# Attention of a four-layer kernel: operand loads, row maxima and first rows at other places in the order

## The chip, the cores and the metric

One core of a Trainium2 chip. The metric is the device time of one execution in microseconds (us), the median of several runs; lower is better.

## The reference

Four layers in a row on x of 1024 tokens by 256 features, each as `x = x + layernorm(layer(layernorm(x)))`:

1. attention with 16 heads of 16 features, no mask, all 1024 tokens attending to all, projections with bias and a low-rank addition;
2. two rounds of a mixture of 8 experts (6 routed, 2 shared);
3. attention with rotary embedding, 16 query heads over 4 key/value heads, causal;
4. a mixture of 8 experts with top-p weights.

The attention cores are what this case is about:

```python
scores = jnp.einsum('bhqd,bhkd->bhqk', q, k) * SCALE
attn = jax.nn.softmax(scores, axis=-1)
out = jnp.einsum('bhqk,bhkd->bhqd', attn, v)
```

with `SCALE = 0.25`; in the third layer (one sequence of 1024 tokens here) the scores above the diagonal are set to minus infinity first.

## The kernel before, in words

The five engines run one after the other a list of stages, each engine with its own instruction stream, tied by semaphores. Both attentions come from the function `attention` (from line 676), called in line 1019 for the first (`att0`) and in line 1616 for the second (`att1`, causal).

**Units, tiles and steps.** A unit is one pair of heads (8 pairs) with one half of the queries (512), 16 units in the order pairs 0 to 7 for the first half, then for the second. A unit needs two kinds of products. *Score tiles*: 128 queries by up to 512 keys for both heads (L794, and L799 adds the causal mask on the diagonal), from which VectorE takes row maxima (`mx`, L918); when a unit's last tile is reduced, `nmd` (L924) holds minus its maxima. *Steps*: 128 keys by 512 queries, transposed (L825), whose exponentials ScalarE takes (`pt`, L884), and which the value product uses two or three steps later (L843). The maxima enter the second kind as additional rows of q: GpSimd splits them in a high and a low part (`nmp`, L744, L746, function `split_max`), TensorE transposes them (L806, `max_rows`), ScalarE evacuates them (`nmt`, L874), and GpSimd sends them by DMA into rows of `q_t` (L752, `place_max`). The first step of unit u waits for that DMA (`s_nmR`). In the first attention a unit has 8 tiles and 8 steps; in the second 4 and 4 in the first half, 8 and 8 in the second.

**The order** is a list `ring`, sorted by due step: tiles, rows items (the transposed maxima) and out items (the transposed outputs of a finished unit). A tile of unit u is due `lead` = 9 steps before the first step of u, and each tile at least one step before the next one. The rows item is due `rows_off` steps after the unit's last tile. Steps before 0 only work off the ring. Ring items share two slots of PSUM banks, so each item waits until the item before the last one is read (`slot_free`): a tile for VectorE's maximum, a rows item for ScalarE. In every step TensorE does in this order: the step's transposed scores, the ring items due, the value product of two (`att0`) or three (`att1`) steps before.

**Operands.** The projections give high and low parts in `parts0`, `parts1`. SyncE stores them to scratch in device memory (L574), in items of some head pairs, and GpSimd loads them from there in another arrangement into `q_t` and `k_t` (L580, `load_rows`). First attention: items 0 to 9 alternate k and q for the pairs 0, 1, 2-3, 4-5, 6-7 (q the first 512 queries only); items 10 and 11 are q of the second half. The semaphores are used in turn by four items, so that SyncE stores item n only when item n - 4 is loaded. The table `LOAD0_AT` (L589) says after which unit's `place_max` GpSimd issues which loads; key -1 is before the attention's first work on GpSimd. Each load waits for its stores. Second attention: five items (k and q pairs 0-1, q pairs 2-7, each of the first half; k and q of the second half), table `LOAD1_AT` (L1471). The score tiles of a unit wait for the items of its pair (`operands0`, `operands1`).

**Around it.** `between` (L286) makes TensorE run a given number of dummy matmuls (L293): 14 before the first attention, 30 before the second. `Project1` projects and rotates q, k of the third layer in six pieces: VectorE multiplies (`rot`, L1544, L1545), GpSimd adds (`qf`, L1526), ScalarE makes the high part (L1515), VectorE the low part (L1535), and after the last of them VectorE writes `vaug` (L1551), for which TensorE waits before the second attention.

Of the kernel before, what the change touches and what calls it, by code (L numbers as in the profile page):

```python
# [15 lines left out]


# [1 line left out]

# [1 line left out]

# [12 lines left out]
NT = T // P  # L34
HALF = 512
# [7 lines left out]
ROW = 64  # L43
# [12 lines left out]
def program(nc, a, out):  # L56
    ctx = ExitStack()
    with ctx:
        ctx.enter_context(nc.sbuf_tensor("arena", [P, ARENA], mybir.dt.uint8))
        build(nc, a, out, ctx)  # L60


def build(nc, a, out, ctx):
# [4 lines left out]
    def sb(name, shape, dt, at):  # L68
        size = int(np.prod(shape[1:])) * (2 if dt == BF16 else 4)
        assert at % 32 == 0 and at + size <= ARENA, (name, at, size)  # L70
        return nc.alloc_sbuf_tensor_at(name, shape, dt, offset=base + at)
# [11 lines left out]
    q0_t = sb("q0_t", [P, PAIRS, T], F32R, C_)  # L83
    k0_t = sb("k0_t", [P, PAIRS, T], F32R, D_)
    q1_t = sb("q1_t", [P, PAIRS, T], F32R, C_)
    k1_t = sb("k1_t", [P, 2, T], F32R, 68 * K)
# [105 lines left out]
    def sem(name):  # L192
        assert name not in sems, name
        sems[name] = ctx.enter_context(nc.semaphore(name))
        return sems[name]

    class Stage:
# [6 lines left out]
        @staticmethod  # L204
        def gpsimd(pool):
            pass
# [13 lines left out]
    stages = []  # L220
    scr_q = nc.dram_tensor("scr_q", [2, P, SLOTS + 1, T], F32).ap()
    scr_k = nc.dram_tensor("scr_k", [2, P, SLOTS + 1, T], F32).ap()
    scr_k1 = nc.dram_tensor("scr_k1", [64, SLOTS + 1, T], F32).ap()
# [62 lines left out]
    def between(count, bank, free):  # L286

        class Between(Stage):
            @staticmethod
            def tensor(pe):  # L290
                free(pe)
                for _ in range(count):
                    pe.matmul(PS[:, bank, :], sel[:, 0, :], sel[:, 0:4, :].rearrange("p e t -> p (e t)"),  # L293
                              start=True, stop=True)
        return Between
# [267 lines left out]
    s_vaug0 = sem("v0_ready")  # L563
# [14 lines left out]
    def load_rows(eng, dst, par, c0, c1, cols, scr, s_done):  # L578

        eng.dma_start(dst[ROW * par:ROW * par + ROW, c0:c1, cols],  # L580
                      scr[HD * c0:HD * c1, :, cols].rearrange("(p d) s t -> (d s) p t", d=HD)).then_inc(s_done, 16)
# [4 lines left out]
        for par in range(2):  # L586
            load_rows(pool, (q0_t, k0_t)[op], par, p0, p1, slice(HALF * h0, HALF * h1), (scr_q, scr_k)[op][par], s_in0[n % 4])

    LOAD0_AT = {-1: (0, 1, 2, 3), 0: (4, 5), 2: (6, 7), 4: (8, 9), 5: (10,), 6: (11,)}  # L589

    def loads0(pool, v):
        for n in LOAD0_AT.get(v, ()):
            if n == 0:
                pool.wait_ge(s_pad, 48)
            load0(pool, n)
# [77 lines left out]

    def attention(tag, causal, q_t, k_t, operands, loads, v_ready, extra_pool, lead, rows_off, pv_lag):
        shared = k_t.shape[1] == 2
        units = [(p, qh) for qh in range(2) for p in range(PAIRS)]
        NU = len(units)
        steps, tstart = [], []  # L680
# [6 lines left out]
        tiles, send = [], []  # L687
# [5 lines left out]
            send.append(len(tiles))  # L693
        n_kh = [1 if causal and qh == 0 else 2 for p, qh in units]

        due = [0] * len(tiles)
        later = NS
        for i in reversed(range(len(tiles))):
            due[i] = later = min(tstart[tiles[i][0]] - lead, later - 1)
        ring = [(due[i], 1, "scores", i) for i in range(len(tiles))]  # L700
        rows_at = [due[send[u] - 1] + rows_off for u in range(NU)]
        ring += [(rows_at[u], 2, "rows", u) for u in range(NU)]
        out_at = [tstart[u + 1] + pv_lag + 1 for u in range(NU)]
        ring += [(out_at[u], 0, "out", u) for u in range(NU)]
# [311 lines left out]
                pool.dma_start(stage[:], a["w_f0"][:, 2048:5120]).then_inc(s_wf_ld[1], 16)  # L1016

    F0_SPLIT = 20
    att0 = attention("att0", False, q0_t, k0_t, operands0, loads0, lambda pe: pe.wait_ge(s_vaug0, NT), split_f0, 9, 3, 2)
    stages.append(att0)  # L1020
    out0 = out_projection("out0", att0, lambda pe: pe.wait_ge(s_wlo, 4), bo_st)
    stages.append(out0)
# [442 lines left out]
    s_vaug1 = sem("v1_ready")  # L1465
    s_a1c = sem("attn1_constants")
    items1 = [("k", 0, 4, 0), ("q", 0, 2, 0), ("q", 2, 8, 0), ("k", 0, 4, 1), ("q", 0, 8, 1)]
    s_st1 = [sem(f"qk1_stored{n}") for n in range(len(items1))]
    s_in1 = [sem(f"qk1_in{n}") for n in range(len(items1))]

    LOAD1_AT = {-1: (0, 1, 2), 0: (3, 4)}  # L1471

    def loads1(pool, v):
        for n in LOAD1_AT.get(v, ()):
            op, p0, p1, hf = items1[n]
            cols = slice(HALF * hf, HALF * hf + HALF)
            pool.wait_ge(s_st1[n], 32 if op == "k" else 64)
            for par in range(2):
                if op == "k":
                    load_rows(pool, k1_t, par, 0, 2, cols, scr_k1[ROW // 2 * par:ROW // 2 * par + ROW // 2], s_in1[n])  # L1480
                else:
                    load_rows(pool, q1_t, par, p0, p1, cols, scr_q[par], s_in1[n])

    def operands1(pe, u):
        for n, (op, p0, p1, hf) in enumerate(items1):
# [3 lines left out]
    class Project1(Stage):  # L1489
# [28 lines left out]
        @staticmethod  # L1518
        def gpsimd(pool):
            pool.wait_ge(post_f0.x, NT)  # L1520
            pool.memset(vaug[:], 1.0).then_inc(s_a1c, 1)
            for n in range(len(units1)):
                pool.wait_ge(s_sin, n + 1)
                if n >= 2:
                    pool.wait_ge(s_qk1l, n - 1)
                pool.tensor_tensor(qf[:, n % 2, :], rot[:, n % 2, 0, :], rot[:, n % 2, 1, :], ALU.add)\  # L1526
                    .then_inc(s_qf1, 1)

        @staticmethod
        def vector(dve):  # L1530
# [81 lines left out]
            split_lo(pool, n // 3, n % 3)  # L1612

    stages.append(Project1)
    stages.append(between(30, 0, lambda pe: None))
    att1 = attention("att1", True, q1_t, k1_t, operands1, loads1, lambda pe: pe.wait_ge(s_vaug1, 1), early_experts, 9, 4, 3)
    stages.append(att1)
    out1 = out_projection("out1", att1, lambda pe: pe.wait_ge(s_a1, len(a1_chunks)), None)
    stages.append(out1)
# [340 lines left out]
```

## Time and profile before

| | |
|---|---|
| time, median of 3 runs | 938.48 us (936.87 to 939.82) |
| the profiled execution's own time | 936.39 us |
| its span | 934.6 us |
| TensorE matmul busy | 858.7 us (92%) |
| VectorE busy | 585.7 us (63%) |
| ScalarE busy | 467.0 us (50%) |
| GpSimd busy | 366.7 us (39%) |
| row maxima on VectorE (L918) | 246.6 us in 224 instructions |
| exponentials on ScalarE (L884) | 222.9 us in 448 |

How to read the profile: PE is TensorE, DVE VectorE, ACT ScalarE, POOL GpSimd, SP SyncE; a q behind the name is the engine's own queue of issues. A timeline row is: start and length in us, engine, line, operation, what is written <- what is read, shapes, count of merged instructions, and in brackets how long the engine was idle before and what ended it. Times count from the start of the span. PE rows of L825 are steps, L794 score tiles; a row x2 is one for each head of the pair. A row length of merged instructions covers all of them. PEclk is the granted TensorE clock as a share of 2.4 GHz.

### The profile page before, as it was taken

The numbers are of one execution on the slowest core, as the hardware profiler recorded it, in microseconds if no ns is written. First come the engines' busy times: TensorE is split into PE (matmuls) and PEld (weight loads), VectorE is DVE, ScalarE is ACT, GpSimd is POOL, SyncE is SP. The second block draws the span as 40 slices with busy tenths as digits, with TensorE's granted clock in tenths as the row PEclk, the third lists the DMA queues.
The fourth block names the chain that finished last, engine by engine and source line by source line (L and its number), as shares of the span: only waits on it lengthen the run. The fifth ranks groups of instructions, "written<-read, shape, count | busy, mean of one in ns | idle before, by whom it ended". The sixth has DMA issues, their size and how long they took to land.

```text
span 934.6 us, 14152 instructions
## 1 busy us (share of the span) xinstructions
PE 858.7 (92%) x5211; PEld 560.1 (60%) x5211; DVE 585.7 (63%) x892; ACT 467.0 (50%) x904; POOL 366.7 (39%) x452
## 2 busy tenths in 40 slices
PE   7868899999898999998989999988999999999994
PEld 5623333333376777776834444357788888888883
DVE  5677889997175777756466777627544444445444
ACT  4116768888746456443125676755424333333423
POOL 3111112440035563524534355512236556555622
PEclk9959999999999999999969999998999999999998
DMA  7785541200001100000692100000110111010001
GB/s 238 165 174 102 105 85 54 70 2 1 2 1 48 45 2 1 1 1 0 183 212 85 55 2 2 3 2 1 68 68 1 68 67 57 12 68 1 1 0 46
DMA packets 22185, 49.04 MB, mean 52 GB/s; under 512 B 5252, under 2 KB 9540, under 8 KB 20836
## 3 DMA queue, kind: packets, MB, share of 16 engines
q0 software_dynamic: 11040, 31.27, 13.4%
q1 hardware_dynamic: 10932, 16.79, 6.9%
q8 instruction: 42, 0.69, 0.3%
q14 instruction: 27, 0.22, 0.1%
q10 hardware_dynamic: 144, 0.07, 0.0%
HBM read 36.58 MB, written 13.63 MB: 54 GB/s over the span
## 4 chain that ended last, share of the span: by engine, by line
PE 52%; DVE 7%; ACT 5%; issue 3%; POOL 1%; ACTq 0%; DVEq 0%; POOLq 0%
PE PS L554 36%; PE PS L843 4%; PE PS L825 4%; PE PS L794 2%; ACT pt L884 2%; DVE stats L332 1%; DVE f_g L1332 1%; PE PS L799 1%; PE PS L293 1%; ACT g_hi L1240 1%; DVE h_lo L1343 1%; PE PS L813 1%; DVE mx L918 1%; PE PS L1146 1%; POOL rstd L346 1%
## 5 line engine op out<-in xcount | busy, mean ns | idle before, releaser
L918 DVE TENSOR_REDUCE mx<-PS 128x2 f32<-128x1024 f32 (+1 forms) x224 | 246.6, 1109 | 53.2 <-PE PS L794 28.5
L884 ACT ACTIVATE pt<-PS 128x512 f32<-128x512 f32 x448 | 222.9, 549 | 91.7 <-PE PS L825 91.6
L1819 DVE TENSOR_TENSOR m_glo<-m_g,m_ghi 128x512 fp32r<-128x512 f32 x64 | 82.5, 1290 | 127.7 <-ACT m_ghi L1799 127.7
L843 PE MATMUL PS<-pt,vaug 128*32 128x256 f32 (+1 forms) x1664 | 141.2, 389 | 1.7 <-ACT o_t L893 0.9
L1835 POOL TENSOR_TENSOR m_sw<-m_s,wb 128x512 f32<-128x512 f32 x64 | 82.7, 1292 | 136.2 <-ACT m_s L1665 112.3
L1665 ACT ACTIVATE m_s<-PS 128x512 f32<-128x512 f32 x64 | 38.3, 598 | 166.5 <-PE PS L554 166.5
L794 PE MATMUL PS<-k_t,q_t 64*128 64x512 f32 (+1 forms) x448 | 98.6, 436 | 21.5 <-DMA q_t<-scr_q 11.5
L825 PE MATMUL PS<-q_t,k_t 64*128 64x512 f32 x448 | 109.5, 484 | 6.7 <-ACT pt L884 6.0
L825 PEld LDWEIGHTS PS<-q_t,k_t 64*128 64x128 f32 x448 | 43.6, 189 | 100.7 <-ACT pt L884 85.3
L554 PE MATMUL PS<-xhi,w_hi 128*128 128x512 f32 x256 | 101.0, 395 | 0.0
L554 PE MATMUL PS<-xlo,w_hi 128*128 128x512 f32 x256 | 100.6, 393 | 0.0
L554 PE MATMUL PS<-xhi,w_lo 128*128 128x512 f32 x256 | 100.6, 393 | 0.0
L843 PEld LDWEIGHTS PS<-pt,vaug 128*32 128x32 f32 x1664 | 35.8, 109 | 60.3 <-ACT pt L884 37.7
L794 PEld LDWEIGHTS PS<-k_t,q_t 64*128 64x128 f32 x448 | 46.6, 203 | 37.7 <-issue 20.8
L1593 POOL TENSOR_TENSOR w_lo<-stage,w_hi 128x1024 fp32r<-128x1024 f32 x24 | 61.8, 2574 | 3.6 <-ACT w_hi L1586 3.1
L752 POOL DMA_DIRECT2D q_t<-nmt x32 | 19.5, 610 | 108.1 <-ACT nmt L874 108.1
L1372 POOL TENSOR_TENSOR f_sw<-f_s,wb 128x512 f32<-128x512 f32 x24 | 31.9, 1328 | 65.0 <-ACT wb L1216 32.9
L554 PEld LDWEIGHTS PS<-xhi,w_hi 128*128 128x128 f32 x256 | 48.8, 190 | 10.4 <-DVE m_g L1815 0.4
L554 PEld LDWEIGHTS PS<-xhi,w_lo 128*128 128x128 f32 x256 | 48.8, 190 | 10.2
L554 PEld LDWEIGHTS PS<-xlo,w_hi 128*128 128x128 f32 x256 | 48.6, 190 | 10.4
L554 PE MATMUL PS<-m_ghi,w_hi 128*128 128x512 f32 x128 | 50.1, 391 | 0.2 <-DVE m_glo L1819 0.2
L554 PE MATMUL PS<-m_glo,w_hi 128*128 128x512 f32 x128 | 49.8, 389 | 0.0
(240 smaller groups left out, 1487.2 us busy)
## 6 DMA issues: line engine op xcount, KB each, us to landing
stage<-in_w_f POOLq DMA_DIRECT2D x7, 1536.0 KB, 7.1
k_t<-scr_k POOLq DMA_DIRECT2D x6, 512.0 KB, 5.8
stage<-in_w_f POOLq DMA_DIRECT2D x6, 512.0 KB, 3.8
k_t<-scr_k POOLq DMA_DIRECT2D x8, 256.0 KB, 5.2
scr_k<-parts SPq DMA_DIRECT2D x8, 256.0 KB, 3.4
q_t<-scr_q POOLq DMA_DIRECT2D x8, 256.0 KB, 7.4
q_t<-scr_q POOLq DMA_DIRECT2D x4, 512.0 KB, 6.5
q_t<-scr_q POOLq DMA_DIRECT2D x2, 1024.0 KB, 10.9
```

Of the source, the lines that this page charges most:

```text
L554: m = pe.matmul(ps, w(c), x(c), start=start and k == 0, stop=stop and k == n - 1)
L752: pool.dma_start(q_t[SLOTS:SLOTS + 97:32, p, HALF * qh:HALF * qh + HALF], nmt[:, v % 2, :])\
L794: m = pe.matmul(PS[:, 2 * (n % 2) + par, 0:w], q_t[rows, p, HALF * qh + P * qt:HALF * qh + P * qt + P], k_t[rows, keys_of(p), HALF * kh:HA ...
L825: m = pe.matmul(PS[:, 4 + (2 * s + par) % 3, q0:HALF], k_t[rows, keys_of(p), P * kt:P * kt + P], q_t[rows, p, HALF * qh + q0:HALF * qh + H ...
L843: m = pe.matmul(PS[32 * j:32 * j + 32, 7, lo - 256 * half:256], vaug[:, kt, w:w + 32], pt[:, s % 4, par, lo:hi], start=kt == 0, stop=s + 1 ...
L884: act.activation(pt[:, s % 4, par, q0:HALF], PS[:, 4 + (2 * s + par) % 3, q0:HALF], ACT.Exp, scale=0.25).then_inc(s_e, 1)
L918: dve.tensor_reduce(mx[:, u % 4, qt:qt + 5:4, kh], PS[:, 2 * (n % 2):2 * (n % 2) + 2, 0:w], AX.X, ALU.max).then_inc(s_max, 1)
L1372: pool.tensor_tensor(f_sw[:, j % 2, :], f_s[:, j % 2, :], wb0[:, q % 2, n - 2, :], ALU.mult)\
L1593: pool.tensor_tensor(w1[e % 2][1][:, piece, :], raw1[e % 2][:, c], w1[e % 2][0][:, piece, :].bitcast(F32), ALU.subtract).then_inc(s_w1l, 1)
L1665: act.activation(m_s[:, k % 3, :], PS[:, 4 + k % 2, :], ACT.Silu).then_inc(s_f1s, 1)
L1819: dve.tensor_tensor(m_glo[:, k % 3, :], m_g[:, k % 2, :], m_ghi[:, k % 3, :].bitcast(F32), ALU.subtract)\
L1835: pool.tensor_tensor(m_sw[:, k % 3, :], m_s[:, k % 3, :], wb1[:, e, HALF * (r // I1):HALF * (r // I1) + HALF], ALU.mult).then_inc(s_f1p, 1)
```

## The change

```diff
-    LOAD0_AT = {-1: (0, 1, 2, 3), 0: (4, 5), 2: (6, 7), 4: (8, 9), 5: (10,), 6: (11,)}
+    LOAD0_AT = {-1: (0, 1, 2, 3, 4, 5), 1: (6, 7), 3: (8, 9), 4: (10,), 5: (11,)}
...
-    def attention(tag, causal, q_t, k_t, operands, loads, v_ready, extra_pool, lead, rows_off, pv_lag):
+    def attention(tag, causal, q_t, k_t, operands, loads, v_ready, extra_pool, lead, first_lead, rows_off, pv_lag):
...
+        def ahead(u):
+
+            return min(lead, first_lead + (tstart[u] - tstart[1]) // 4) if u else lead
+
         due = [0] * len(tiles)
         later = NS
         for i in reversed(range(len(tiles))):
-            due[i] = later = min(tstart[tiles[i][0]] - lead, later - 1)
+            u = tiles[i][0]
+            due[i] = later = min(tstart[u] - ahead(u), later - (1 if ahead(u) == lead else 0.75))
         ring = [(due[i], 1, "scores", i) for i in range(len(tiles))]
-        rows_at = [due[send[u] - 1] + rows_off for u in range(NU)]
+        rows_at = [ceil(due[send[u] - 1]) + (rows_off if u and ahead(u) > 6 else 1) for u in range(NU)]
...
-    att0 = attention("att0", False, q0_t, k0_t, operands0, loads0, lambda pe: pe.wait_ge(s_vaug0, NT), split_f0, 9, 3, 2)
+    att0 = attention("att0", False, q0_t, k0_t, operands0, loads0, lambda pe: pe.wait_ge(s_vaug0, NT), split_f0, 9, 5, 3, 2)
...
-    LOAD1_AT = {-1: (0, 1, 2), 0: (3, 4)}
+    LOAD1_AT = {-1: (2,), 2: (3, 4)}
+
+    def load1(pool, n):
+        op, p0, p1, hf = items1[n]
+        cols = slice(HALF * hf, HALF * hf + HALF)
+        pool.wait_ge(s_st1[n], 32 if op == "k" else 64)
...
     def loads1(pool, v):
         for n in LOAD1_AT.get(v, ()):
...
+            load1(pool, n)
...
                 pool.tensor_tensor(qf[:, n % 2, :], rot[:, n % 2, 0, :], rot[:, n % 2, 1, :], ALU.add)\
                     .then_inc(s_qf1, 1)
+                if n == 3:
+                    load1(pool, 0)
+                    load1(pool, 1)
...
-    stages.append(between(30, 0, lambda pe: None))
-    att1 = attention("att1", True, q1_t, k1_t, operands1, loads1, lambda pe: pe.wait_ge(s_vaug1, 1), early_experts, 9, 4, 3)
+    stages.append(between(15, 0, lambda pe: None))
+    att1 = attention("att1", True, q1_t, k1_t, operands1, loads1, lambda pe: pe.wait_ge(s_vaug1, 1), early_experts, 9, 4, 4, 3)
```

`load1` is the body that `loads1` had. The new schedule, worked out from this code: in the first attention unit 1 is due 5 steps ahead of its first step, unit 2 7 and all from unit 3 on 9, with tiles of units 1 and 2 0.75 of a step apart; 13 tiles and unit 0's rows item precede step 0 (16 and one before), and the tiles in steps 0 to 8 are 12 (9 before). Unit 0's rows item comes right behind its last tile (three tiles later before). In the second attention the leads are 4, 5, 6, 7, 8 for units 1 to 5 and 9 from unit 6 on; 13 tiles and two rows items precede step 0 (16 and three before).

## Rows read from the trace of the kernel before

**Rows 1.** Waits, whole span: who waited for whom, us in total, times, longest

```profile
PE PS L794 <- DMA q_t<-scr_q: 11.5, 4, 4.4
```

**Rows 2.** Timeline of VectorE, first attention

```profile
41.21 9.14 DVE L918 TENSOR_REDUCE mx<-PS 128x2 f32<-128x1024 f32 x8 [3.96 <-PE PS L794]
50.39 0.17 DVE L924 TENSOR_REDUCE nmd<-mx 128x8 f32<-128x16 f32 x1
...
76.48 0.17 DVE L924 TENSOR_REDUCE nmd<-mx 128x8 f32<-128x16 f32 x1
...
130.31 0.17 DVE L924 TENSOR_REDUCE nmd<-mx 128x8 f32<-128x16 f32 x1
...
168.39 6.20 DVE L918 TENSOR_REDUCE mx<-PS 128x2 f32<-128x1024 f32 x5
...
229.94 0.17 DVE L924 TENSOR_REDUCE nmd<-mx 128x8 f32<-128x16 f32 x1
```

**Rows 3.** VectorE in two stretches: stretch, its length, busy, granted clock, DMA share, GB/s

```profile
50.56:76.48 25.92, 19.01 (x17) 0.61 0.64 123
130.48:141.31 10.83, 10.13 (x11) 1.00 0.59 97
```

**Rows 4.** Timeline of TensorE, first attention

```profile
58.98 0.63 PE L825 MATMUL PS<-q_t,k_t 64*128 64x512 f32 x2
63.97 0.80 PE L794 MATMUL PS<-k_t,q_t 64*128 64x512 f32 x2 [4.36 <-DMA q_t<-scr_q]
...
70.70 0.50 PE L825 MATMUL PS<-q_t,k_t 64*128 64x512 f32 x2
...
91.64 0.80 PE L825 MATMUL PS<-q_t,k_t 64*128 64x512 f32 x2
...
93.80 0.79 PE L825 MATMUL PS<-q_t,k_t 64*128 64x512 f32 x2
```

**Rows 5.** Timelines of GpSimd and of SyncE's queue, first attention

```profile
54.50 1.21 POOL L580 DMA_DIRECT2D k_t<-scr_k  x2
...
41.87 3.45 SPq L574 DMA_DIRECT2D scr_q<-parts  x4
...
48.50 3.03 SPq L574 DMA_DIRECT2D scr_q<-parts  x4
```

**Rows 6.** Page, DMA issues: count, size of each, median us to landing

```profile
q_t<-scr_q POOLq DMA_DIRECT2D x8, 256.0 KB, 7.4
...
q_t<-nmt POOLq DMA_DIRECT2D x32, 8.0 KB, 1.8
```

**Rows 7.** Timeline of GpSimd, second attention: loads of items 3 and 4

```profile
476.16 1.22 POOL L580 DMA_DIRECT2D k_t<-scr_k  x2
477.34 1.41 POOL L580 DMA_DIRECT2D q_t<-scr_q  x2
```

**Rows 8.** Tile nmt, 480 to 482: landing of the maxima sent at 480.7

```profile
L752 POOL DMA_DIRECT2D q_t<-nmt x1: 642/642/642, 480.7 to 480.7; - x1
...
DMA to landing us min/median/max: 10.2/10.2/10.2
```

**Rows 9.** Timeline of TensorE, second attention

```profile
459.68 8.69 PE L293 MATMUL PS<-sel 96*128 96x512 f32 x30
...
481.82 0.58 PE L794 MATMUL PS<-k_t,q_t 64*128 64x256 f32 x2
...
485.04 0.79 PE L825 MATMUL PS<-q_t,k_t 64*128 64x512 f32 x2
```

**Rows 10.** Stretches: length, busy by engine, clock, DMA; first L293 alone, then all

```profile
463.30:468.40 5.10, 5.07 (x22) 3.82 (x21) 1.00 1.10 341
...
496.00:510.00 14.00, 13.07 (x117) 6.00 (x115) 9.11 (x16) 8.70 (x25) 7.31 (x21) 1.00 0.27 78
```

**Rows 11.** Timeline of GpSimd, the fifth rotary sum

```profile
453.19 1.67 POOL L1526 TENSOR_TENSOR qf<-rot 128x512 f32<-128x512 f32 x1 [1.10 <-DVE rot L1545]
```

**Rows 12.** Tile parts, 453.2 to 454: landing of the last stores of item 1

```profile
DMA to landing us min/median/max: 2.0/2.2/2.3
```

**Rows 13.** Tile q_t, 458.8 to 460.1: landing of item 1's loads

```profile
DMA to landing us min/median/max: 6.5/7.5/8.5
```

**Rows 14.** Tile parts, 459.3 to 465: landing of item 4's stores

```profile
DMA to landing us min/median/max: 8.7/10.4/11.1
```

More of the change, by code:

```diff
@@ L18 @@
 from contextlib import ExitStack
+from math import ceil
 import numpy as np
@@ L1469, in build @@
     s_in1 = [sem(f"qk1_in{n}") for n in range(len(items1))]
-    LOAD1_AT = {-1: (0, 1, 2), 0: (3, 4)}
+    LOAD1_AT = {-1: (2,), 2: (3, 4)}
[3 more added lines that the diff above has]
+        pool.wait_ge(s_st1[n], 32 if op == "k" else 64)
+        for par in range(2):
+            if op == "k":
+                load_rows(pool, k1_t, par, 0, 2, cols, scr_k1[ROW // 2 * par:ROW // 2 * par + ROW // 2], s_in1[n])
+            else:
+                load_rows(pool, q1_t, par, p0, p1, cols, scr_q[par], s_in1[n])
     def loads1(pool, v):
         for n in LOAD1_AT.get(v, ()):
[L1475 to L1482, printed above, removed]
+            load1(pool, n)
     def operands1(pe, u):
```

## The prediction

> **What bounds the kernel now.** The totals average stages with different limits and say nothing about the two attention stages that the change touches, so I began with the waits: TensorE stood four times for a transfer of q from the scratch copy, 11.5 us in all, once for 4.4 us [rows 1]. Next I read VectorE's timeline in the first attention. It takes one row maximum per score tile, in order, and closes each unit (a pair of heads by 512 queries) with one small reduction into `nmd`, so these reductions are a clock for the stage. The reader should see three distances between them: the nine units from 130.31 to 229.94 took 99.6 us, 11.07 each; the four from 76.48 to 130.31 took 53.8, which is 9.6 us more than four such units; the two from 50.39 to 76.48 took 26.1 [rows 2]. In the undisturbed part five tiles take 6.20 us, 1.24 each [rows 2], and VectorE is busy 10.13 of 10.83 us of a unit [rows 3]: **VectorE's row maxima set the pace**, one tile and one step per 1.24 us.
>
> The holes are loads that come late. Unit 2's scores are first wanted in step 0, right behind the matmuls at 58.98; GpSimd issues items 4 and 5 from 54.50 on, after it has sent unit 0's maxima [rows 5], and TensorE goes on at 63.97 after 4.36 us of waiting [rows 4]. Units 4 and 6 have the same hole, and lose 9.6 / 2 = 4.8 us each. After a hole TensorE runs at the 1.2 GHz level: the steps at 91.64 and 93.80, with matmul pairs of 0.80 us, are 2.16 us apart, and a pair is back at 0.50 in the step of 70.70 [rows 4].
>
> **The change, part by part.**
>
> *Items 6 to 9 (units 4 to 7) one unit earlier.* They are issued in steps 4 and 19, behind the maxima of units 1 and 3, where steps 11 and 27 did it. From first issue to use a group took 63.97 - 54.50 = 9.5 us [rows 4, 5], less than one unit; issued one unit (11 us) earlier, data that came 4.8 us late is 6 us early. The stores that feed items 6 and 7 are all issued by 51.5 [rows 5], ahead of step 4. Gain **9.6 us**. Items 10 and 11 move too; nothing waits long for them today: 0. The issues themselves (about 0.6 us each) hide in GpSimd's idle time between two units' maxima; without that cover they would cost 2.4 us a group.
>
> *Items 4 and 5 ahead of the attention.* GpSimd now waits for their stores (item 5: issued from 41.87 to 45.3 [rows 5], in memory some 4 us later, about 49) and ends issuing near 50.5, just when unit 0's maxima are there (50.56 [rows 2]): 0 to 0.5 us. The hole at 60 goes, but unit 0's row of maxima, 8 KB, now stands behind up to 1.5 MB of loads in GpSimd's queue. Such a transfer usually lands in 1.8 us [rows 6]; the one issued at 480.7, behind loads issued until 478.7 [rows 7], took 10.2 [rows 8]. The Trainium skill (DMA: Bandwidth & Descriptors, section "Queues, rings and completion order") states it as a rule: each DMA engine takes descriptors in ring order, and an increment lands only after every earlier write of that engine. By that rule the first rows land with item 5, and the trace agrees.
>
> *Shorter first lead, first rows at once.* Today 16 tiles and one rows item precede step 0; then 13 and one. The three tiles aren't saved: VectorE sets the pace, and they come back in steps 0 to 8, with 12 tiles where 9 were. What counts is VectorE's idle time up to unit 2's `nmd`. Before: 25.92 - 19.01 = 6.9 us [rows 3]. After, in three terms. TensorE waits for unit 0's split and transposes it before it makes the next tile: 1.75 us, from the chain `nmd` 0.17, two GpSimd instructions, transpose, and the 0.8 us that a tile needs at the low clock. Step 0 waits for the first rows: issued at 52.1, behind item 5, whose load is issued about 49.5 and takes the 7.4 us of its kind [rows 6], they land near 57.3. With nothing ahead they would be there at 53.9, and step 0 would go at 56.5, behind tile 12; at worst 52.1 + 10.2 = 62.3. I take 57.3, as item 5 alone is mostly left by then; VectorE idles 0.85. Steps 0 to 3 run at the low clock, as now, 1.9 us of gaps. Sum 4.5, gain 6.9 - 4.5 = **2.4 us** (bounds: 2.6 lost with the rows at 62.3, 5 gained if TensorE keeps VectorE fed).
>
> *Second attention: 15 fillers fewer.* The 30 dummy matmuls run from 459.68 to 468.3 [rows 9]; the last 22 of them take 5.10 us, 0.232 each, at the high clock [rows 10]. The 15 that go are of these: **3.5 us**, if what they cover is done by 464.8. Two covers. (a) The load of q item 1, issued behind GpSimd's fourth rotary sum once its stores have landed: the last issued about 453.6, landing 2.3 us [rows 12], so 455.9; with the slowest landing of today, 8.5 us [rows 13], it is there at 464.4. (b) That wait stands ahead of the fifth and sixth sum, which began at 453.19 [rows 11]: 455.9 + 1.2 for two issues + 2 x 1.67 = 460.4; ScalarE's high part, VectorE's low part and `vaug` follow at about 0.7 us each: 462.5, and TensorE waits for `vaug`. Both hide, by 0.4 and 2.3 us. If the stores took the 11.1 us of today's last ones [rows 14], `vaug` came at 471.3, and the start 3 us later than now.
>
> *Second attention: lead 4 growing to 9.* Three tiles and one rows item fewer stand before step 0: 485.04 - 481.82 = 3.2 us [rows 9]. Against it: the wait for the first maxima, 1.5 us; and the three tiles return in steps 0 to 8, where TensorE is the busiest engine (13.07 of 14 us [rows 10]), 3 x 0.6 = 1.8. Net 0 (bounds: 2.5 lost at the low clock, 2 gained). Items 3 and 4 are loaded behind unit 2's maxima and wanted in step 16, over 20 us later, where the wait behind such loads was 10.2 [rows 8]: 0. Their four issues hold up one causal mask, whose product comes three steps later: 0.
>
> **Sum:** 9.6 + 2.4 + 3.5 + 0 = 15.5 us. The profiled execution took 936.39, which gives 920.9; the median of the three runs, 938.48, is 2.1 above it and gives 923.0. I forecast 922.
>
> **The rivals.** (1) *First rows late:* unit 0's maxima land at 62.3 instead of 57.3, 5.0 us less: gain 10.5, 927. For it the 10.2 us row; against it, that less was left to move in front here. (2) *Tiles repaid free:* TensorE and VectorE fit the deferred tiles into gaps, 2.6 us more in the first attention and 2 in the second: 917.5. For it: no output transposes in steps 0 to 8; against: VectorE idles only 0.7 us a unit [rows 3]. (3) *The move does not cure the lateness:* the stores wait for earlier loads, and units 4 and 6 keep their 9.6 us: gain 5.9, 932. Against it, those stores are issued by 51.5. (4) *Slower:* with a thin lead TensorE pauses for maxima and rows so often that its clock stays at 1.2 GHz in the first units of both attentions. A step then costs 2.16 - 1.24 = 0.92 us more; from 15.5 / 0.92 = 17 extra slow steps on the change loses; 30 give 936.4 - 15.5 + 27.6 = 948.5. For it: the pairs are slow at every start; against: the holes that lower the clock go. The Trainium skill (TensorE: Matmul & The Clock Gate, Part 1) has the clock lowered after idling, to half the speed; by its ratio a step would take 2.48 and the point be 12 steps.
>
> **How the numbers follow.** Forecast 0.62, rival 1 0.15, rival 2 0.12, rival 3 0.05, rival 4 0.03, a mix near no change 0.03. The range 916 to 928 takes in the forecast with its bounds and rivals 1 and 2. A difference under 0.3% (2.8 us) can't be told from none; so faster 0.94, same 0.03, slower 0.03.
>
> **What the changed profile would show.** `nmd` distances of 11.0 us from unit 3 on; no wait of TensorE for q transfers at units 2, 4 and 6; step 0 of the first attention near 57.3, held by the rows' transfer (at 56.5 the queue did not matter, at 62 rival 1 holds); first scores of the second attention 3.5 us earlier, right behind the fillers. A unit of 15.9 us left, or a wait for `vaug`, would prove the matching step wrong.

## The result and the profile after

The changed kernel took 929.67 us (median of 4 runs, 923.91 to 933.80) against 939.15; the ratio is 0.989, 95% interval 0.986 to 0.992. That is 9.5 us faster where 15.5 to 17 were forecast, and outside the range of 916 to 928. The profiled execution took 932.29 us, its span was 930.2. Ratios, here and below, leave out the disturbed runs: one in e9 (1551.67 us, the profiled one), one of the kernel before beside it (1551.58) and four of e8's seven. In the changed kernel L800 is the old L794 (score tiles), L831 the old L825 (steps), L924 and L930 the old L918 and L924 (`mx`, `nmd`), L758 the old L752 (maxima into q), L812 the old L806 (maxima transposed), L294 the old L293 (dummy matmuls).

The first attention gained what the prediction said. VectorE's timeline there (start, length, instruction, idle before), to be held against [rows 2]:

```profile
39.91 9.15 DVE L924 TENSOR_REDUCE mx<-PS 128x2 f32<-128x1024 f32 x8 [3.98 <-PE PS L800]
49.09 0.17 DVE L930 TENSOR_REDUCE nmd<-mx 128x8 f32<-128x16 f32 x1
...
72.42 0.17 DVE L930 TENSOR_REDUCE nmd<-mx 128x8 f32<-128x16 f32 x1
...
83.41 0.17 DVE L930 TENSOR_REDUCE nmd<-mx 128x8 f32<-128x16 f32 x1
...
94.42 0.17 DVE L930 TENSOR_REDUCE nmd<-mx 128x8 f32<-128x16 f32 x1
...
127.49 0.17 DVE L930 TENSOR_REDUCE nmd<-mx 128x8 f32<-128x16 f32 x1
...
216.20 0.17 DVE L930 TENSOR_REDUCE nmd<-mx 128x8 f32<-128x16 f32 x1
```

From the first row maximum to the last `nmd`: 216.20 - 39.91 = 176.29 us, where before it was 229.94 - 41.21 = 188.73; 12.4 us less, 12.0 forecast. The reader sees 11.0 us from unit to unit and no 15.9, and TensorE has no wait for a load of q left at units 2, 4 and 6. The early part, TensorE around step 0 (56.04), to be held against [rows 4]:

```profile
49.96 0.37 PE L812 MATMUL PS<-ident,nmp 128*16 128x128 f32 x1 [2.31 <-POOL nmp L752]
50.26 1.22 PE L800 MATMUL PS<-k_t,q_t 64*128 64x512 f32 x4
...
56.04 0.79 PE L831 MATMUL PS<-q_t,k_t 64*128 64x512 f32 x2 [0.61 <-DMA q_t<-nmt]
```

TensorE waits for the first maxima, and step 0 for their transfer, which took 5.1 us to land (the landing of that one, issued at 50.92, from the view of the tile `nmt`):

```profile
DMA to landing us min/median/max: 5.1/5.1/5.1
```

Then the second attention. TensorE's timeline, to be held against [rows 9]:

```profile
444.94 6.30 PE L294 MATMUL PS<-sel 96*128 96x512 f32 x15
...
464.89 0.80 PE L831 MATMUL PS<-q_t,k_t 64*128 64x512 f32 x2
...
473.14 0.79 PE L831 MATMUL PS<-q_t,k_t 64*128 64x512 f32 x2
...
482.42 0.80 PE L831 MATMUL PS<-q_t,k_t 64*128 64x512 f32 x2
...
493.42 0.79 PE L831 MATMUL PS<-q_t,k_t 64*128 64x512 f32 x2
...
503.16 0.79 PE L831 MATMUL PS<-q_t,k_t 64*128 64x512 f32 x2
...
512.07 0.50 PE L831 MATMUL PS<-q_t,k_t 64*128 64x512 f32 x2
...
626.00 8.56 PE L294 MATMUL PS<-sel 96*128 96x512 f32 x37
```

The rows of L831 are the steps 0, 4, 8, 12, 16 and 20, the first of a unit each. Step 0 comes 19.95 us after the first dummy matmul, 5.4 us earlier than before (485.04 - 459.68 = 25.36). But step 20 comes 47.2 us after step 0. Before, it came after 31.6; steps 4 to 20 of the kernel before (step 0, at 485.04, is in [rows 9]) and its next group of dummy matmuls:

```profile
492.30 0.80 PE L825 MATMUL PS<-q_t,k_t 64*128 64x512 f32 x2
...
498.48 0.50 PE L825 MATMUL PS<-q_t,k_t 64*128 64x512 f32 x2
...
504.63 0.51 PE L825 MATMUL PS<-q_t,k_t 64*128 64x512 f32 x2
...
510.70 0.50 PE L825 MATMUL PS<-q_t,k_t 64*128 64x512 f32 x2
...
516.67 0.50 PE L825 MATMUL PS<-q_t,k_t 64*128 64x512 f32 x2
...
630.53 8.57 PE L293 MATMUL PS<-sel 96*128 96x512 f32 x37
```

The lengths tell it: a pair of matmuls takes 0.79 or 0.80 in every one of these steps up to 503.16, and 0.50 from 498.48 on before. Of all steps, the narrower ones too, 0 to 19 are slow in the changed kernel, and 0 to 4 before. Step 0 to step 20 is 47.2 - 31.6 = 15.6 us longer, 5.4 were gained ahead of it, and the whole stretch from the first dummy matmul to the next group of them after the attention (626.00) grew from 170.85 to 181.06 us: 10.2 lost. The span fell by 4.4: 12.4 gained and 10.2 lost in the two attentions, and 2.3 that lie ahead of 444.94 and outside the first attention's row maxima; no run ties these to the change. The granted clock shows the level. TensorE in 20 us stretches (length, busy, granted clock as a share of 2.4 GHz, DMA share, GB/s), the changed kernel:

```profile
452.00:472.00 20.00, 16.37 (x80) 0.64 0.62 153
472.00:492.00 20.00, 19.11 (x106) 0.50 0.82 132
492.00:512.00 20.00, 20.00 (x111) 0.50 0.23 73
512.00:532.00 20.00, 19.45 (x169) 1.00 0.20 55
```

and the kernel before, 15 us later in its span:

```profile
467.00:487.00 20.00, 16.38 (x80) 0.66 1.07 229
487.00:507.00 20.00, 18.96 (x148) 0.83 0.42 83
507.00:527.00 20.00, 18.85 (x164) 1.00 0.25 77
```

At 1.2 GHz the rows show TensorE busy for 20.00 of 20.00 us, with 111 instructions, where there are 169 at 2.4. What stood against it was not a wait but the clock. And it was not there in every run: the four runs have mean clocks of 0.944 (932.29, 933.80 us), 0.955 (927.05) and 0.957 (923.91). No run lies near the median of 929.67: it is the mean of the two in the middle, one of each kind. So the experiments had to say which part of the change brings the long stretch at 1.2 GHz, and what each part is worth.

### The profile page after: what moved, and what is told of

The parts are those of the page before. It is cut to its first block, busy times and chain, and to the rows that moved or that the text cites. A ratio compares the mean times of both kernels' runs of the same rounds, so it can differ in the third digit from the quotient of the medians.

```text
span 930.2 us, 14122 instructions
## 1 busy us (share of the span) xinstructions
PE 865.3 (93%) x5196; PEld 560.8 (60%) x5196; DVE 586.1 (63%) x892; ACT 467.3 (50%) x904; POOL 365.8 (39%) x452
## 3 DMA queue, kind: packets, MB, share of 16 engines
q0 software_dynamic: 11040, 31.27, 13.5%
## 4 chain that ended last, share of the span: by engine, by line
PE 54%; DVE 7%; ACT 4%; issue 3%; POOL 1%; ACTq 0%; DVEq 0%; POOLq 0%
PE PS L555 36%; PE PS L849 5%; PE PS L831 4%; PE PS L800 2%; PE PS L805 1%; ACT pt L890 1%; DVE stats L333 1%; DVE f_g L1338 1%; ACT g_hi L1246 1%; DVE h_lo L1349 1%; PE PS L294 1%; PE PS L819 1%; DVE mx L924 1%; POOL rstd L347 1%; PE PS L1152 1%
## 5 line engine op out<-in xcount | busy, mean ns | idle before, releaser
L924 DVE TENSOR_REDUCE mx<-PS 128x2 f32<-128x1024 f32 (+1 forms) x224 | 246.7, 1110 | 48.5 <-PE PS L805 26.0
L849 PE MATMUL PS<-pt,vaug 128*32 128x256 f32 (+1 forms) x1664 | 146.2, 398 | 1.8 <-ACT o_t L899 0.9
L831 PE MATMUL PS<-q_t,k_t 64*128 64x512 f32 x448 | 112.2, 496 | 7.0 <-ACT pt L890 5.7
L831 PEld LDWEIGHTS PS<-q_t,k_t 64*128 64x128 f32 x448 | 44.7, 194 | 106.5 <-ACT pt L890 84.5
L800 PE MATMUL PS<-k_t,q_t 64*128 64x512 f32 (+1 forms) x448 | 100.2, 444 | 8.0 <-DVE mx L924 6.9
L800 PEld LDWEIGHTS PS<-k_t,q_t 64*128 64x128 f32 x448 | 48.1, 210 | 24.0 <-DVE mx L924 16.4
L758 POOL DMA_DIRECT2D q_t<-nmt x32 | 19.6, 613 | 86.3 <-ACT nmt L880 86.3
```

The costliest lines, as they stand in the source:

```text
L758: pool.dma_start(q_t[SLOTS:SLOTS + 97:32, p, HALF * qh:HALF * qh + HALF], nmt[:, v % 2, :])\
L800: m = pe.matmul(PS[:, 2 * (n % 2) + par, 0:w], q_t[rows, p, HALF * qh + P * qt:HALF * qh + P * qt + P], k_t[rows, keys_of(p), HALF * kh:HA ...
L831: m = pe.matmul(PS[:, 4 + (2 * s + par) % 3, q0:HALF], k_t[rows, keys_of(p), P * kt:P * kt + P], q_t[rows, p, HALF * qh + q0:HALF * qh + H ...
L849: m = pe.matmul(PS[32 * j:32 * j + 32, 7, lo - 256 * half:256], vaug[:, kt, w:w + 32], pt[:, s % 4, par, lo:hi], start=kt == 0, stop=s + 1 ...
L924: dve.tensor_reduce(mx[:, u % 4, qt:qt + 5:4, kh], PS[:, 2 * (n % 2):2 * (n % 2) + 2, 0:w], AX.X, ALU.max).then_inc(s_max, 1)
```

## The experiments

All were timed beside the kernel before, in three groups (e1 to e4, e5 to e8, e9 to e12); before had medians of 939.44, 939.76 and 940.05. "Clock" is a run's mean granted clock. Where experiments of different groups are compared, it is by their ratios to the kernel before.

**e1, the changed kernel again.** No edit.

> The changed kernel unchanged, five more rounds. Its profile showed the first attention 12.4 us shorter and the second 10 us longer, with the granted clock at 0.50 from 458 to 512 us. Theory (the second attention's slow stretch is there in some executions only): the times scatter over about 10 us, 923 to 934, and the mean clock of each run goes with them, 0.957 for the shortest and 0.944 for the longest. Rival (it is there in every execution, and the times scatter for another reason): all runs have a clock of 0.944 to 0.946.

929.74 us, ratio 0.990 (0.9865 to 0.9935). Three runs had clock 0.944 and took 933.06, 933.48 and 934.43; three had 0.955 to 0.957 and took 925.52, 925.96 and 926.43. The profile was one of the long ones and looks as the first did. The theory holds: two kinds of execution, 7 to 8 us apart, told by the clock. The short kind is 13.5 us below the kernel before, so it misses the forecast 15.5 too, by 2.

**e2, the first attention's part alone.**

```diff
-    LOAD1_AT = {-1: (2,), 2: (3, 4)}
+    LOAD1_AT = {-1: (0, 1, 2), 0: (3, 4)}
...
-                if n == 3:
-                    load1(pool, 0)
-                    load1(pool, 1)
...
-    stages.append(between(15, 0, lambda pe: None))
+    stages.append(between(30, 0, lambda pe: None))
```

and `first_lead` None for the second attention, which keeps the lead at 9 and the rows at their old place.

> Only the first attention's part of the change; the second attention with its old loads, 30 fillers and lead 9 throughout. Theory (the second attention's part causes the slow stretch): 12 us below the kernel before, 926 to 927, scatter no wider than before (3 us), clock 0.956 or more. Rival (the slow stretch is the chip's chance, or comes from the first attention's change): scatter up to 935 here too, with 0.944 in the long ones.

925.46 us, ratio 0.985 (0.983 to 0.9875); clocks 0.959 to 0.961, scatter 2.6 us. So the first attention's part is worth 14 us, more than the whole change, and the second attention's part takes some 4 us back at the median: nearly nothing in e1's short executions (926.0), 8 in its long ones.

**e3, the changed kernel with the old lead in the second attention.**

```diff
-    ... early_experts, 9, 4, 4, 3)
+    ... early_experts, 9, None, 4, 3)
```

> The changed kernel with the old lead of 9 steps in the second attention (16 tiles and three rows items ahead of step 0), its early loads and 15 fillers kept. If the thin lead causes the slow stretch: 922 to 924 in all runs (3.5 us below the first attention's part alone), the clock back at 1.0 within 9 us of step 0 as before. If the missing fillers cause it: 922 to 934 in scatter and 0.50 for some 40 us after step 0 in the profile or in some runs' mean clock.

925.34 us, ratio 0.984 (0.981 to 0.986), clocks 0.955 to 0.961: no run at 0.944 with 15 dummy matmuls, and in the profile the level is back in step 9. But 925.3 is not the 922 to 924 expected in all runs.

**e4, the changed kernel with 30 dummy matmuls.**

```diff
-    stages.append(between(15, 0, lambda pe: None))
+    stages.append(between(30, 0, lambda pe: None))
```

> The changed kernel with 30 fillers instead of 15 ahead of the second attention, its thin lead kept. If the thin lead causes the slow stretch: it stays, 926 to 937 in scatter, clock 0.944 in the long runs. If the missing fillers cause it: 926 to 927 throughout, and the clock back at 1.0 within 9 us of step 0.

929.76 us, ratio 0.991 (0.988 to 0.994). Two runs at 0.944 (935.57, 935.65), the others at 0.955 to 0.960 (925.21 to 930.44). So the mean clocks say that the long stretch comes with the thin lead also behind 30 dummy matmuls; the profile is of the shortest run and does not show it. It shows what the thin lead does in a short execution:

```profile
447.55 8.65 PE L294 MATMUL PS<-sel 96*128 96x512 f32 x30
...
470.36 0.80 PE L831 MATMUL PS<-q_t,k_t 64*128 64x512 f32 x2
...
483.23 0.39 PE L831 MATMUL PS<-q_t,k_t 64*128 64x256 f32 x2
...
505.33 0.50 PE L831 MATMUL PS<-q_t,k_t 64*128 64x512 f32 x2
```

The level is back in step 6 (483.23; such a pair takes 0.58 at the low level). Step 0 comes 22.81 us after the first dummy matmul and step 20 57.78 after it. In e2, with the same 30 and the old lead,

```profile
445.33 9.58 PE L294 MATMUL PS<-sel 96*128 96x512 f32 x30
...
471.19 0.79 PE L831 MATMUL PS<-q_t,k_t 64*128 64x512 f32 x2
...
503.27 0.50 PE L831 MATMUL PS<-q_t,k_t 64*128 64x512 f32 x2
```

it is 25.86 and 57.94: the thin lead brings step 0 forward by 3 us and has given all of it back by step 20, as the forecast of net 0 said. The loss lies in the long executions alone.

**e5, of the change only the first attention's load table.** As e2, and `first_lead` None in the first attention too.

> Of the whole change only the new load table of the first attention; its lead stays at 9 steps and its rows item three tiles behind the maxima. The first attention's whole part measured 925.5. Theory (VectorE paces that stage, so the thin lead there pays 1.75 us for the first maxima and gets nothing back): 923.5 to 925.5, the distance from the first row maximum to unit 2's nmd 31 us against 32.5 in the changed kernel and 35.3 before. Rival (the thin lead brings the 3.4 us of its three tiles): 928 to 929.

926.75 us, ratio 0.986 (0.983 to 0.989), against 0.985 for e2: by time the two can't be told apart. The trace tells them apart a little: VectorE's clock of the stage in e5,

```profile
42.20 9.15 DVE L924 TENSOR_REDUCE mx<-PS 128x2 f32<-128x1024 f32 x8 [4.41 <-PE PS L800]
51.38 0.17 DVE L930 TENSOR_REDUCE nmd<-mx 128x8 f32<-128x16 f32 x1
...
73.53 0.17 DVE L930 TENSOR_REDUCE nmd<-mx 128x8 f32<-128x16 f32 x1
...
217.35 0.17 DVE L930 TENSOR_REDUCE nmd<-mx 128x8 f32<-128x16 f32 x1
```

needs 73.53 - 42.20 = 31.3 us up to unit 2's `nmd` (32.5 in the changed kernel, 35.3 before) and 175.15 in all (176.29, 188.73). The loads alone bring 13.6 us; the thin lead costs 1.1 of it. The other profiles agree: from first row maximum to last `nmd` it is 176.25 to 177.10 in the five with the thin lead (the changed kernel and e1 to e4), and 174.59 to 175.17 in the five with the old one (e5, e6, e10, e11, e12). The rival's 3.4 us gain is refuted.

**e6, all loads and 15 dummy matmuls, old leads in both.**

```diff
-    ... split_f0, 9, 5, 3, 2)
+    ... split_f0, 9, None, 3, 2)
...
-    ... early_experts, 9, 4, 4, 3)
+    ... early_experts, 9, None, 4, 3)
```

> All loads of the change and 15 fillers, but the old lead and old place of the first rows in both attentions. Theory (only the loads and the missing fillers are worth something): 921 to 924, no run with a mean clock of 0.944. Rival (the leads matter in the first attention): 925 to 928.

922.16 us, ratio 0.9805 (0.978 to 0.983), six runs between 921.75 and 923.30, clocks 0.956 to 0.958. It beats the kernel before by 17.6 us and the changed one, by the ratios, by some 8. TensorE in the second attention, the same stretches as above:

```profile
452.00:472.00 20.00, 16.13 (x79) 0.63 0.53 139
472.00:492.00 20.00, 19.68 (x137) 0.69 0.95 163
492.00:512.00 20.00, 19.03 (x166) 1.00 0.26 79
```

The start is as slow as in the changed kernel, and TensorE as busy; but the clock is up again from about 484 (0.69 over 20 us is 12.4 us at 0.50 and the rest at 1.00). With step 0 at

```profile
444.87 6.26 PE L294 MATMUL PS<-sel 96*128 96x512 f32 x15
...
467.38 0.79 PE L831 MATMUL PS<-q_t,k_t 64*128 64x512 f32 x2
```

22.5 us after the first dummy matmul, it is 2.6 us later than in the changed kernel, but step 20 comes after 57.0 us where it took 67.1.

**e7 and e8, dummy matmuls in TensorE's idle time,** on the changed kernel (e7) and on e6 (e8):

```diff
+                def warm(count):
+                    for _ in range(count):
+                        pe.matmul(PS[:, 7, :], sel[:, 0, :], sel[:, 0:4, :].rearrange("p e t -> p (e t)"),
+                                  start=True, stop=True)
...
                         n += 1
+                        if s < 0:
+                            warm(1 if causal else 2)
+                    if 0 <= s < pv_lag:
+                        warm(4 if causal else 3)
```

> The changed kernel with dummy matmuls put into TensorE's idle time of both attentions' starts: two (first) or one (second) behind each ring item before step 0, three or four behind each of the first steps. If the long low-clock stretch is what the thin lead costs, and the pauses ahead of step 0 are what lowers the clock: no run at 0.944, 920 to 924, granted clock 1.0 at step 0 of the second attention. If the pauses are not the cause: still two groups of runs 8 us apart.

> The same dummy matmuls on the kernel of all loads, 15 fillers and old leads. If the clock level at the start is worth what the slow steps cost (some eight to twelve steps at up to 0.92 us in each attention): 910 to 916. If the dummy matmuls delay the tiles as much as the clock gains: 921 to 925.

e7 took 940.74 us, ratio 0.999 (0.997 to 1.001): four runs of 935.33 to 936.35 at clocks 0.960 and 0.961, eight of 938.75 to 941.68 at 0.952 to 0.956. e8 took between 927.65 and 934.01 in three runs (ratio 0.990) and 943 to 950.5 in the other four. Both expectations of gains failed. No run of e7 is at 0.944, but it has two groups of runs still, about 5 us apart. TensorE in e7's second attention, in one of the shorter runs; step 0 is at 476.92, at the low level:

```profile
465.00:475.00 10.00, 10.00 (x37) 0.50 0.04 12
475.00:485.00 10.00, 10.00 (x39) 0.50 0.49 93
485.00:490.00 5.00, 5.00 (x25) 0.50 1.54 214
```

The rows show no gap at all for 25 us, and the clock stays at 1.2 GHz. At that level each dummy matmul costs 0.4 us ahead of a tile, so what was to fill idle time became the bound. That TensorE's pauses in this stretch are what keeps the clock down is refuted.

**e9, items 6 to 11 moved, nothing else.** On the kernel before:

```diff
-    LOAD0_AT = {..., 0: (4, 5), 2: (6, 7), 4: (8, 9), 5: (10,), 6: (11,)}
+    LOAD0_AT = {..., 0: (4, 5), 1: (6, 7), 3: (8, 9), 4: (10,), 5: (11,)}
```

> The kernel before with items 6 to 11 of the first attention moved as in the change; items 4 and 5 stay behind unit 0's maxima, every lead is old. Theory (the holes of units 4 and 6 are worth the 9.6 us of the prediction and nothing comes back): 9.6 below before, 929 to 931, with unit 2's nmd still 35.3 us after the first row maximum. Rival (a part of the gain is clock or contention in the first units): 932 to 935.

The ratio is 0.989 (0.985 to 0.994): 9.9 us of 940 (6 to 14 by the interval), with 9.6 expected; the five runs are 926.93 to 933.10, two at clocks of 0.959 and 0.961 (near 927), three at 0.952 (931.5 to 933). The interval does not keep out the rival's 932 to 935. The `nmd` distance was not seen.

**e10, e6 with the first rows of the second attention sent at once.**

```diff
-            ... (rows_off if not first_lead or u and ahead(u) > 6 else 1) ...
+            ... (1 if causal and u == 0 else rows_off) ...
```

> All loads of the change, 15 fillers, old leads of 9; only unit 0's rows item of the second attention stands right behind its last tile. The same without that measured 922.2. If waiting for the first maxima is what brings the long low-clock stretch: runs at 0.944 in mean clock, 930 or more, among 922s. If it takes the thin lead's tiles in the first steps: 922 to 924 in all runs.

922.99 us, ratio 0.9825 (0.979 to 0.986): five runs from 921.78 to 923.33 at 0.957 to 0.960, one of 928.93 at 0.946. The early rows item gains nothing and does not bring the stretch regularly.

**e11, e6 with a lead of 6 steps growing to 9 in the second attention.**

```diff
-    ... early_experts, 9, None, 4, 3)
+    ... early_experts, 9, 6, 4, 3)
```

> As e6, but the second attention's lead starts at 6 steps (not 4, not 9) and grows to 9. If the long stretch comes with the amount of score work put back into the first steps: fewer or no runs at 0.944, median 922 to 926. If any shorter lead with its 0.75 spacing brings it: two groups of runs as in the changed kernel, 921 and 930.

927.55 us, ratio 0.986 (0.982 to 0.990). Four runs at clock 0.950 (927.46 to 929.76), two at 0.957 (922.94, 923.31). The profile is one of the four:

```profile
452.00:472.00 20.00, 16.39 (x80) 0.64 0.51 122
472.00:492.00 20.00, 19.87 (x110) 0.50 1.05 186
492.00:512.00 20.00, 19.12 (x145) 0.83 0.29 81
```

Here the stretch ends around 499 (0.83: 6.8 of the 20 us at 0.50), between the 484 of e6 and the 512 of the changed kernel. Neither expectation fits as it stands: the groups are two, but they are only 5 us apart, so it looks as if the stretch were the longer, the thinner the lead. That is one profile for the lead of 6 and two long ones for 4, and e4's short execution shows that the lead alone does not fix the length.

**e12, e6 with 8 dummy matmuls.**

```diff
-    stages.append(between(15, 0, lambda pe: None))
+    stages.append(between(8, 0, lambda pe: None))
```

> As e6 with 8 fillers instead of 15 ahead of the second attention. If those fillers, which run at half clock (6.3 us for 15), still delay the first score tile: up to 2 us less, 920 to 921. If the load of item 1 or vaug is late next: 922, and TensorE shows a wait for one of them ahead of the first score tile.

922.85 us, ratio 0.981 (0.977 to 0.986), 918.33 to 926.01, not to be told from e6. TensorE's timeline in e12, and the first tile in e6:

```profile
446.16 3.76 PE L294 MATMUL PS<-sel 96*128 96x512 f32 x8
449.89 0.47 PE L800 MATMUL PS<-k_t,q_t 64*128 64x128 f32 x2
...
468.08 0.79 PE L831 MATMUL PS<-q_t,k_t 64*128 64x512 f32 x2
...
500.72 0.50 PE L831 MATMUL PS<-q_t,k_t 64*128 64x512 f32 x2
```

```profile
451.06 0.33 PE L800 MATMUL PS<-k_t,q_t 64*128 64x128 f32 x2
```

The first tile follows the dummy matmuls at once, 2.5 us earlier than in e6 with nothing late, but the tiles then run at half clock (0.47 for a pair of the narrowest, 0.33 in e6), and step 0 comes 21.9 us after the first dummy matmul against 22.5. The level is back in step 6 here and in step 9 in e6, and step 20 comes after 54.6 us against 57.0. So this profile keeps the 2.4 us of the dummy matmuls; the time does not show them.

## Why the prediction was wrong

*Items 6 to 9 earlier, 9.6 us:* right. In the changed kernel's trace units 4 and 6 lost their holes (9.7 of the 12.4 us lie behind unit 2's `nmd`), and e9 measured 9.9, if with a wide interval.

*Items 4 and 5 earlier, and the thin lead of the first attention, 2.4 us together:* right in sum and nearly so in its terms. Unit 2's `nmd` came 2.8 us sooner (VectorE idle 4.2 us up to it, 4.5 said); the wait for the first maxima was 1.83 us (1.75 said), step 0 was held by the rows' transfer, behind item 5's load, for 0.61 us (0.85 said). Two sizes under that last one were off and cancelled, which is luck: item 5 was issued from 46.5 and not 49.5, and took 8.5 us and not 7.4. The landing of 5.1 us lies between the 1.8 with nothing ahead and the 10.2 of [rows 8]. e5 adds what the sum had hidden: the load move alone is worth more than the two together, and the thin lead costs 1.1. Rival 1 (rows at 62.3) did not come, and rival 2 neither: the thin lead lost in the first attention, and in the second lost or brought nothing.

*15 dummy matmuls fewer, 3.5 us:* mis-sized. The prediction took 0.232 us for each that goes, as the last 15 ran at 2.4 GHz. But with 15 left all of them ran at 1.2 GHz (6.30 us for 15), since the level stayed low over that time and what was cut is the later, faster part. The first tile came 6.23 us after the first dummy matmul, where it was 8.62: 2.4 us. Its covers held, `vaug` was ready at 448.7 and the tile went at 451.17. With the old leads e3 against e2 shows next to none of it in the time (0.984 and 0.985), e6 against e5 0.6% (0.9805 and 0.9861), both with overlapping intervals.

*Lead 4 growing to 9 in the second attention, net 0, bounds 2.5 lost and 2 gained:* this is **the step that failed**. Step 0 did come earlier, 5.4 us in the profile of the two terms together (5.2 by the prediction's 3.5 + 1.7), though the wait for the first maxima was 2.16 us and not 1.5. The failed part is the price of the three tiles that come back in steps 0 to 8, 3 x 0.6 us, with 2.5 us lost as the worst: it took for granted that the clock rises at the same step as before. In short executions that holds nearly enough (step 6 in e4, and net 0 against e2). In the long ones, 7 of 16, the stretch at 1.2 GHz lasts until step 20 in place of step 5, and the way from step 0 to step 20 grows by 15.6 us. The bound of 2.5 us counted only the tiles at the low clock and not a longer low clock. The prediction had this outcome as rival 4, at a fair price: 0.92 us a slow step, where 15.6 us on 15 more slow steps make 1.04, the returned tiles included. It gave it 0.03 of chance, asked of it that it should come in both attentions, and kept it out of the range. The cause that it named, pauses of TensorE, does not explain how long the level stays: from 492 to 512 us the rows show none, and in e7, with the pauses filled, it stayed for 25 us all the same. Whether they made it fall was not separated; TensorE had waited 2.16 us, up to 455.90, before it fell at about 457.5. Against rival 4 it said that the holes that lower the clock go. They did, in the first attention; the second had none of them to lose.

Part of the miss is chance. The two short executions of the changed kernel, 923.91 and 927.05, lie in the range of 916 to 928, and the two long ones outside; the median hangs on how many of each were drawn.

What the runs show of it: with a second lead of 4, 7 of 16 runs (the changed kernel, e1, e4) have a mean clock of 0.944. With 9, of 38 runs (e2, e3, e5, e6, e9, e10 and e12) one is below 0.948: 928.93 us at 0.946, in e10. The kernel before is not free of it, with single runs at 0.943, 0.944 and 0.947. With 6 it is 0.950 in 4 of 6. So the thin lead makes the long stretch frequent; between the changed kernel and e3 nothing differs but it and the spacing and rows' place that come with it. What stays open is why the level stays down, and why in some executions only. Idle time in the rows is not it; nor are the dummy matmuls ahead of the attention (e4), and the early rows item brought at most one such run of six (e10). Whether it is the number of tiles in the first steps or their closer spacing was not separated; e11 changes both, as the change does.

## What to carry to other kernels

A lead that is cut short is not saved work: the tiles come back in the first steps, and there they meet whatever is slowest at that time, here TensorE at its low clock. Price work that is moved into a stage's start by rows from that start, at its clock level, and let the low level last longer in the worse bound. Cure late operands by moving their issues first (e5, the first attention's loads alone, has 13.0 of the 17.6 us that e6 gains), and check before a small transfer what is ahead of it in its queue. Where the time of a kernel falls in groups, look at each run's mean clock before comparing medians.

## What was not expected of the hardware

TensorE's granted clock stayed at 1.2 GHz for 25 us in e7 and for some 40 in the changed kernel while its rows show next to none idle (0.00 of the 25 from 465 to 490, and 0.9 of the 40 from 472 to 512). The ends of these rows are modelled, so pauses too short to see in them are not excluded. The Trainium skill (TensorE: Matmul & The Clock Gate, Part 1) has sustained matmul activity release the lower clock; by their busy time these rows disagree. And the same kernel on the same chip leaves the low level at different times: e1's six runs fall into clocks of 0.944 and 0.955 to 0.957, worth 8 us of 930.
